# Key-value sum on TensorE: four 32-column tiles of two heads in place of two 64-column tiles of four heads

## The diff under test

A group is 32 channels (two heads) instead of 64 (four heads). For each token tile, channel half and rotation part there are four products with 32 stationary columns, 32 value columns and the column of ones, each into its own 32 partitions of the bank, where there were two with 64 columns each way. The number of matmuls of `gather_kv` doubles. The sums that DVE adds are 33 elements wide instead of 65, the masking into `kv_bd` is four operations on 32 partitions instead of two on 64, `v_sb` holds eight groups of 32 instead of four of 64, and the mask and the value bias that are loaded become narrower.

```diff
-G = 64
+G = 32
+BLOCKS = P // G
...
-        rows = sb("rows", [P, 2 * P + D])
+        rows = sb("rows", [P, P + D + C * G])
         sel_in, b_k = rows[:, 0:P], rows[:, P:P + D]
-        b_v = rows[:, P + D:2 * P + D].rearrange("p (c e) -> p c e", c=C)
+        b_v = rows[:, P + D:P + D + C * G].rearrange("p (c e) -> p c e", c=C)
...
-        v_sb = sb("v_sb", [P, T, 2 * C, VW])
+        v_sb = sb("v_sb", [P, T, BLOCKS * C, VW])
...
-                    for h in range(2):
+                    for h in range(BLOCKS):
                         half = slice(G * h, G * h + G)
                         ins = nc.vector.tensor_tensor(
                             kv_bd[half, :, :, G * h:G * h + G].rearrange("p s c e -> p c s e"),
...
                 for t in range(T):
                     for c in range(C):
                         for s in range(2):
-                            for h in range(2):
+                            for h in range(BLOCKS):
                                 d0 = c * P + h * G
                                 ins = nc.tensor.matmul(kv_out[h * G:(h + 1) * G, 2 * c + s, 0:G + 1], k_rot[:, t, s, d0:d0 + G],
-                                                       v_sb[:, t, 2 * c + h, 0:G + 1], start=t == 0 and c == 0 and s == 0,
+                                                       v_sb[:, t, BLOCKS * c + h, 0:G + 1], start=t == 0 and c == 0 and s == 0,
                                                        stop=t == T - 1, skip_group_check=True)
                 ins.then_inc(kv_done, 1)
...
-    b_v = bias[2].reshape(c, 2, G)
-    b_v = np.concatenate([np.broadcast_to(b_v[:, h].reshape(1, c * G), (G, c * G)) for h in range(2)])
+    b_v = bias[2].reshape(c, BLOCKS, G)
+    b_v = np.concatenate([np.broadcast_to(b_v[:, h].reshape(1, c * G), (G, c * G)) for h in range(BLOCKS)])
```

## The program it belongs to

```python
xn = _layernorm(x)
q, k, v, u = split(xn @ Wqkvu.T + bqkvu)          # 16 heads of 16 channels
q, k = lrpe(silu(q)), lrpe(silu(k))               # each: [t * cos(theta * n), t * sin(theta * n)]
qk  = einsum('bhmd,bhnd->bhmn', q, k)
out = einsum('bhmn,bhne->bhme', qk, v)            # the kernel computes q @ (k.T @ v) per head instead
out = layernorm(out) * ln_w + ln_b
attn = (u * out) @ Wout.T + bout
return x + attn + ffn(xn)                         # ffn: sigmoid(xr @ W_r.T) * (relu(xk @ W_k.T)**2 @ W_v.T)
```

## Baseline

| | before |
|---|---|
| median of 3 runs | 286.7 us (286.66 to 287.03) |
| profiled execution, its own time | 285.84 us |
| span of its profile | 284.1 us |
| mean granted TensorE clock | 0.975 |
| PE busy | 258.5 us (91% of the span) |
| PE weight loads (PEld) busy, beside the matmuls | 215.0 us (76%) |
| DVE busy | 217.7 us (77%) |
| ScalarE (ACT) busy | 192.6 us (68%) |
| GpSimd (POOL) busy | 43.0 us (15%) |

### Its profile

How to read it: one execution, slowest core, us unless ns; L and a number is a source line. 1 busy time by engine, 2 the same in 40 slices (tenths; PEclk the granted TensorE clock), 3 DMA queues, 4 the chain that set the end, 5 groups by cost and what they waited for, 6 DMA issues and landing times.

```text
span 284.1 us, 4994 instructions
## 1 busy us (share of the span) xinstructions
PE 258.5 (91%) x1730; PEld 215.0 (76%) x1730; DVE 217.7 (77%) x481; ACT 192.6 (68%) x347; POOL 43.0 (15%) x66
## 2 busy tenths in 40 slices
PE   2699977997999799999999999999999998589975
PEld 2587856886888688988888888888898887378953
DVE  3884797569659779887788799777777899739873
ACT  2677967839936983899198946897359846476560
POOL 2311022003002000420024002400012005303110
PEclk9979997999999999999999999999999999979997
DMA  7603103100400110020032003000120012010211
GB/s 238 269 7 107 44 1 107 43 2 0 148 2 0 74 78 0 2 74 2 0 148 66 13 2 139 10 2 0 74 77 1 2 74 76 0 73 2 76 74 74
DMA packets 4488, 15.50 MB, mean 55 GB/s; under 512 B 496, under 2 KB 624, under 8 KB 4336
## 3 DMA queue, kind: packets, MB, share of 16 engines
q1 hardware_dynamic: 4176, 14.68, 14.2%
q10 hardware_dynamic: 288, 0.50, 0.7%
HBM read 10.99 MB, written 4.19 MB: 53 GB/s over the span
## 4 chain that ended last, share of the span: by engine, by line
PE 70%; DVE 12%; ACT 8%; issue 4%; POOL 3%; DMA 1%; ACTq 0%; DVEq 0%; POOLq 0%
PE ch_ps L927 28%; PE tok_ps L911 12%; PE ch_ps L920 12%; PE tok_ps L974 7%; PE kv_ps L960 4%; ACT x_in L305 3%; PE turn_ps L899 3%; PE turn_ps L985 2%; DVE stats L560 1%; DMA x_in<-x_tm 1%; DVE xn_lo L740 1%; PE tok_ps L914 1%; DVE xk_mix L697 1%; DVE stats L580 1%; DVE q_rot L643 1%
## 5 line engine op out<-in xcount | busy, mean ns | idle before, releaser
L326 ACT ACTIVATE k_sb<-tok_ps 128x256 f32<-128x256 f32 x32 | 12.3, 385 | 36.2 <-PE tok_ps L914 36.1
L268 POOL TENSOR_TENSOR rstd<-ve,neg_half 128x2 f32<-128x2 f32 x16 | 18.3, 1143 | 86.0 <-DVE nmr L588 86.0
L260 POOL TENSOR_TENSOR rstd<-ve,neg_half 128x4 f32<-128x4 f32 (+1 forms) x9 | 11.1, 1236 | 130.5 <-DVE nmr L572 130.5
L911 PE MATMUL tok_ps<-w_hi,xn_hi 128*128 128x512 f32 x64 | 25.9, 405 | 1.3 <-DVE xn_lo L593 1.3
L920 PE MATMUL ch_ps<-xn_hi,w_hi 128*128 128x512 f32 x64 | 26.8, 418 | 0.0
L911 PE MATMUL tok_ps<-w_lo,xn_hi 128*128 128x512 f32 x64 | 25.9, 405 | 0.0
L911 PE MATMUL tok_ps<-w_hi,xn_lo 128*128 128x512 f32 x64 | 25.8, 403 | 0.0
L920 PE MATMUL ch_ps<-xn_hi,w_lo 128*128 128x512 f32 x64 | 25.8, 402 | 0.0
L920 PE MATMUL ch_ps<-xn_lo,w_hi 128*128 128x512 f32 x64 | 25.7, 402 | 0.0
L637 DVE TENSOR_TENSOR k_rot<-k_sb,rot 128x512 f32<-128x512 f32 x32 | 21.2, 685 | 2.0 <-ACT k_sb L326 1.2
L392 ACT ACTIVATE z_th<-tok_ps,nmr,rstd 128x256 f32<-128x256 f32 x28 | 14.3, 566 | 10.9 <-POOL nmr L270 10.9
(11 more groups left out here) (131 smaller groups left out, 692.0 us busy)
## 6 DMA issues: line engine op xcount, KB each, us to landing
y<-x_cm SPq DMA_DIRECT2D x8, 512.0 KB, 3.9
x_in<-x_tm SPq DMA_DIRECT2D x7, 512.0 KB, 3.3
out<-y SPq DMA_DIRECT2D x7, 512.0 KB, 2.6
q_rot<-w_qkvu SPq DMA_DIRECT2D x2, 512.0 KB, 6.2
q_rot<-w_mix SPq DMA_DIRECT2D x1, 1024.0 KB, 8.6
x_in<-x_tm SPq DMA_DIRECT2D x2, 256.0 KB, 4.3
out<-y SPq DMA_DIRECT2D x2, 256.0 KB, 2.0
rows<-bias_rows ACTq DMA_DIRECT2D x1, 256.0 KB, 5.0
```

Of the source, the lines that this page charges most:

```text
L268: nc.gpsimd.tensor_tensor(rstd2[:, at], ve2[:, at], neg_half[:, at], ALU.pow).then_inc(rstd2_ready, 1)
L326: nc.scalar.activation(k_sb[:, t], tok_ps[t % 2][:, 0:D], ACT.Silu).then_inc(k_ready, 1)
L911: nc.tensor.matmul(tok_ps[t % 2][:], x_parts[xp][:, c, t * P:(t + 1) * P], w_parts[wp][:, c, K0:K0 + 2 * D], start=c == 0 and (xp, wp) == ...
```

## Forecast, written ahead of the run

The prediction took TensorE as the limit where the change acts: eight sums at about 1.1 instead of 2.02 us save 7.4 us, two thirds on the chain, 5 us. It gave 281.5 us, between 279 and 299.

## Measured

Change in run time: -1.5%.

| | before | after |
|---|---|---|
| median | 286.68 us (286.44 to 287.03, 4 runs) | 282.26 us (281.78 to 282.85, 4 runs) |
| ratio | | 0.9846, 95% interval 0.9823 to 0.9869 |
| profiled execution, own time / span | 285.84 / 284.1 us | 282.49 / 280.7 us |
| PE busy | 258.5 us | 252.9 us |
| PE weight loads busy | 215.0 us | 208.7 us |

The account below looks back on a forecast made before the run.

Parts of the forecast that it names:

- two tiles sharing the array: TensorE's key-value sums: two records took 63 ns because two column tiles run side by side; four would make 7 ns a record.
- strongest rival: TensorE's key-value sums: 31.6 ns is the issue pace of load-matmul pairs; 2.02 us more a sum, about 299 us; chance 35%.
- The price of a record: Key-value sums on TensorE: 33 columns cost 29 ns, four side by side 7 ns; a sum 1.1 us with drain, against 2.02.
- Two thirds: Share of TensorE's 7.4 us saving over eight sums that lies on the chain and reaches the end: 5 us.
- The narrower additions: VectorE's additions lose 32 of 65 elements: about 34 ns each, 1.6 us in all, off the path.

## Afterwards

### Why the prediction was right

**The main cause.** The kernel is 4.4 us faster (286.68 to 282.26 us) because a key-value sum takes TensorE 1.23 us instead of 2.02, and six of the eight sums lie on the chain that sets the end: 6 x 0.79 = 4.7 us, less 0.6 us given back in three steps, makes 4.1 us. The result's interval is 3.8 to 5.1 us and holds this; a second comparison of the two kernels gave 287.12 and 283.54 us, 3.6 us. The sum is shorter because four 32-column tiles work side by side and each has half the columns to load and half to stream. With the same records put into only two tiles the sum took 2.15 us and the kernel 286.9 us, ratio to before 1.0014 (0.9983 to 1.0044).

**Side by side, or a pace of issue.** The prediction read two tiles sharing the array out of 63 ns for two records, where one record of 65 columns, priced by the unsplit float32 records, would need 57 ns alone. Its strongest rival was that 31.6 ns was the pace at which pairs of load and matmul are issued, with 299 us as the outcome. The rival is out: after the change 128 records take 1.23 us, 9.6 ns each. The Trainium skill, "TensorE: Matmul & The Clock Gate", section "Back-to-back issue gap", states a floor of about 25 ns for matmuls of up to 64 columns; for records that go to different column tiles the trace disagrees, with 9.6 ns. The page "TensorEngine Tiling (Array Packing)", section "Key Properties", of the Trainium skill states that different tiles can load weights and multiply in parallel; this the trace agrees with, 9.6 ns in four tiles against 16.8 in two.

**The price of a record.** Foretold were 7 ns and 0.9 us a sum, with a drain 1.1; measured are 9.6 ns and 1.23 us. The estimate divided the price of 33 columns, 29 ns, by four. In the timeline the 128 records of a sum span 1.30 us from the first start to the last end with a median length of 0.197 us, so starts lie (1.30 - 0.197) / 127 = 8.7 ns apart, 35 ns in each tile: the short record is some 20% dearer than its columns foretold. In two tiles the same records start (2.22 - 0.195) / 127 = 15.9 ns apart, 32 ns in each tile, so about half of that comes only with four tiles; why is not shown. A sum saves 0.79 us where 0.92 was foretold, and the eight save 6.3 us, not 7.4. This is the term of the sum that was mis-sized.

**What part reaches the end.** Two thirds was taken from the shares of the chain, 4% of the span against 16.7 us busy. It is six of eight, 4.7 of the 6.3 us, and then a part comes back: in steps 4 to 6 TensorE now waits 0.2 us for the low part of the squared k, since ScalarE does two affine operations ahead of it and the saving of 0.79 us is more than the slack that this had. With the squares put ahead of the affine operations the 36 matmuls behind the sum took 8.60 us on the chain, with the order of the change 8.82, before the change 8.61. What is left, 65% (4.1 / 6.3), is close to the two thirds by luck: the prediction had neither the 75% nor the wait that takes a part of it back. With 6.3 instead of 7.4 us saved, 4.1 us arrive where 5 were foretold.

**VectorE.** The narrower additions were to save 34 ns each and nothing at the end. They went from 278 to 245 ns; with additions as wide as before in the changed kernel it took 283.95 us, beside 283.54 us of the change on the same chip, ratios to before 0.9874 and 0.9885 with intervals of 0.4% to each side. Nothing at the end is not quite right: behind the last sum the additions, the bias and the masking lie on the chain, and this stretch took 3.42 us after the change and 3.69 with the wide additions, so the narrow ones are worth 0.27 us there. The four masking operations on 32 partitions, which the prediction did not name, take most of that back: they keep VectorE busy for 1.17 us where the two on 64 took 0.85, and before the change the stretch took 3.50 us.

**The forecast's own figures.** 286.7 less 5 is 281.7 us, and no term accounts for the 281.5 that was given. The rival's 11 to 16 us make 298 to 303 us, of which the range, up to 299, holds only the lower end. At a bound of 2% both the 1.8% that was foretold and the 1.5% that was measured count as the same, to which the prediction gave 0.06: its chances do not fit its own sum.

**What the prediction did not separate.** It halved loads and streams together and so did not need to say which one counts. Both do. Four tiles that still streamed 65 columns took 1.95 us a sum and 286.46 us, no gain; two 64-column tiles that streamed 33 and 32 columns in two records took 3.86 us a sum and 299.1 us.

### What to carry to other kernels

When only diagonal blocks of a small product are wanted, splitting it into more column tiles paid here as the stationary and the streamed side shrank together: the records double, but what fits the five layouts measured is that a record costs about its longer side divided by the number of tiles side by side. Splitting one side alone gave nothing or cost 12 us here. Before pricing such a gain at the end, look for the operand with the least slack behind the shortened stretch: here an operand behind ScalarE's queue order came just in time for 0.6 of the 0.79 us, and the other 0.2 us came back as a wait.

### What the runs showed of the hardware that was not expected

A record with half the stream was hardly faster when its stationary side stayed 64 columns wide: 30.2 ns from two tiles with 33 or 32 streamed columns, against 31.6 with 65. And TensorE took pairs of weight load and matmul at 8.7 ns from start to start over 128 of them, far below the (2.09 - 0.222) / 63 = 29.7 ns that two wide tiles showed.

The granted clock in some stretches differs between executions of one program. The last 12 feed-forward matmuls on the chain took 4.59 us in the profile before, 3.04 us in the one after, and 4.59 us again in the second profile of the changed kernel, at a mean granted clock of 0.63, 1.00 and 0.63; ahead of them TensorE had idled for 1.9 us in all three. The 12 projection matmuls at 46 to 51 us took 3.96, 4.70 and 2.79 us in the same three profiles, at 0.69, 0.57 and 1.00, behind an idle stretch of 3.50, 3.66 and 1.65 us. Profiles of these kernels can therefore differ by 1.5 us and more at the clock alone, and a gain of 0.6 us has to be read from the chain.
